# The second token tile of small experts as two column tiles, and slot rows loaded by SyncE's queue

## The diff under test

An expert with at most 192 rows is now a case of its own. Its second token tile holds at most 64 rows, and these are loaded twice, on partitions 0 to 63 and 64 to 127. In the down product that tile is computed as two products of 64 weight columns (the tokens) with 256 moving columns (one half of the output width each), the first into the PSUM partitions 0 to 63, the second into 64 to 127. Scaling and scatter of this tile take 256 columns on 128 partitions; the scatter addresses half rows by ids that the router now stores as well. The last width stays 192. The row loads move from ScalarE's queue to SyncE's, four loads per expert, each group issued behind the weights of the expert before. The core of the diff:

```diff
-WIDTHS = (CAP, 2 * P, 2 * P - 32, 2 * P - 64)
+HALF, DH = P // 2, D // 2
+WIDTHS = (CAP, 2 * P, 2 * P - 32, P + HALF)
...
         def by_load(eng, e, body):
             load = eng.value_load(t.load[0:1, ds(e, 1)], min_val=0, max_val=T)
             with eng.If(load > (CT - 1) * P):
-                body(CT)
+                body(CT, False)
             with eng.Else():
-                body(CT - 1)
+                with eng.If(load > P + HALF):
+                    body(CT - 1, False)
+                with eng.Else():
+                    body(CT - 1, True)
         def by_width(eng, e, body):
...
         @block.sync
         def _(sp):
-            with sp.Fori(0, E0 // 2) as j:
+            def load_weights(e, p):
+                sp.dma_start(wg[p][:, :, :], d["w_gate"][ds(e, 1), :, :, :].rearrange("o p c f -> (o p) c f")).then_inc(weights_in[p], 16)
+                sp.dma_start(wu[p][:, :, :], d["w_up"][ds(e, 1), :, :, :].rearrange("o p c f -> (o p) c f")).then_inc(weights_in[p], 16)
+                for k, (f, m) in enumerate(FT0):
+                    sp.dma_start(wd[p][0:m, k, :], d["w_down"][ds(e, 1), f:f + m, :].rearrange("o f d -> (o f) d")).then_inc(weights_in[p], 16)
+            def load_rows(e, p):
+                def rows(at, n):
+                    return d["slots"][ds(e * CAP + at, n), :]
+                def body(n, halved):
+                    sp.dma_start(xs[p][0:HALF, 1, :], rows(P, HALF)).then_inc(xs_in[p], 16)
+                    sp.dma_start(xs[p][HALF:P, 1, :], rows(P if halved else P + HALF, HALF)).then_inc(xs_in[p], 16)
+                    if n == CT:
+                        sp.dma_start(xs[p][:, 0, :], rows(0, P)).then_inc(xs_in[p], 16)
+                        sp.dma_start(xs[p][:, 2, :], rows(2 * P, P)).then_inc(xs_in[p], 16)
+                    else:
+                        sp.dma_start(xs[p][0:HALF, 0, :], rows(0, HALF)).then_inc(xs_in[p], 16)
+                        sp.dma_start(xs[p][HALF:P, 0, :], rows(HALF, HALF)).then_inc(xs_in[p], 16)
+                by_load(sp, e, body)
+            def next_weights(e, p):
+                sp.wait_ge(out_done, CT * (e + 1))
+                load_weights(e, p)
+            def next_rows(e, p):
+                sp.wait_ge(tp_ready, CT * (e - 1))
+                sp.sem_inc(rows_used, 1)
+                sp.wait_ge(meta_ready, 4 * (e - 1))
+                sp.sem_inc(rows_used, 1)
+                load_rows(e, p)
+            load_rows(0, 0)
+            load_weights(0, 0)
+            load_rows(1, 1)
+            load_weights(1, 1)
+            next_rows(2, 0)
+            with sp.Fori(1, E0 // 2 - 1) as j:
                 for p in range(2):
...
+                    next_weights(2 * j + p, p)
+                    next_rows(2 * j + p + 1, 1 - p)
+            next_weights(E0 - 2, 0)
+            next_rows(E0 - 1, 1)
+            next_weights(E0 - 1, 1)
         @block.gpsimd
         def _(pool):
+            half_rows = d["y"].rearrange("r (h c) -> (r h) c", h=2)
             def add_rows(e, p):
-                def body(n):
+                def body(n, halved):
                     pool.wait_ge(eo_ready, 2 + CT * (e + 1))
-                    pool.wait_ge(meta_ready, 2 * (e + 1))
+                    pool.wait_ge(meta_ready, 4 * (e + 1))
                     pool.sem_inc(adding, 1)
                     for s in range(n):
+                        if s == 1 and halved:
+                            pool.indirect_dma_start(out=half_rows, out_offset=bass.IndirectOffsetOnAxis(ap=back[p][:, s:s + 1], axis=0),
+                                                    in_=eo[p][:, s, 0:DH], in_offset=None, compute_op=ALU.add).then_inc(added, 16)
+                            continue
                         pool.indirect_dma_start(out=d["y"], out_offset=bass.IndirectOffsetOnAxis(ap=back[p][:, s:s + 1], axis=0),
                                                 in_=eo[p][:, s, :], in_offset=None, compute_op=ALU.add).then_inc(added, 16)
                     for s in range(n, CT):
...
         @block.scalar
         def _(act):
...
-            def load_rows(e, p):
-                def body(n):
-                    act.dma_start(xs[p][:, 0:n, :], d["slots"][ds(e * CAP, n * P), :].rearrange("(s p) d -> p s d", p=P)).then_inc(xs_in[p], 16)
-                by_load(act, e, body)
-            def reload(e, p):
-                act.wait_ge(meta_ready, 2 * (e + 1))
-                act.wait_ge(tp_ready, CT * (e + 1))
-                load_rows(e + 2, p)
...
             def take_meta(j, e, p):
-                def body(n):
-                    dve.wait_ge(xs_in[p], 16 * (j + 1))
+                def body(n, halved):
+                    dve.wait_ge(xs_in[p], 64 * (j + 1))
                     dve.tensor_copy(weight[p][:, 0:n], xs[p][:, 0:n, ds(e + WCOL, 1)].rearrange("p s o -> p (s o)")).then_inc(meta_ready, 1)
-                    dve.tensor_tensor(back[p][:, 0:n], xs[p][:, 0:n, IDCOL], t.spare_row[:, 0:n], ALU.max).then_inc(meta_ready, 1)
+                    if not halved:
+                        dve.tensor_tensor(back[p][:, 0:n], xs[p][:, 0:n, IDCOL], t.spare_row[:, 0:n], ALU.max).then_inc(meta_ready, 3)
+                        return
+                    dve.tensor_tensor(back[p][:, 0:1], xs[p][:, 0:1, IDCOL], t.spare_row[:, 0:1], ALU.max).then_inc(meta_ready, 1)
+                    for k in range(2):
+                        at = slice(HALF * k, HALF * (k + 1))
+                        dve.tensor_tensor(back[p][at, 1:2], xs[p][at, 1:2, IDCOL + 1 + k], t.spare_row[at, CT:CT + 1], ALU.max).then_inc(meta_ready, 1)
                 by_load(dve, e, body)
             def hidden_and_out(j, p, first=False, last=False):
...
                         dve.wait_ge(silu_ready, u + 1)
                         dve.tensor_tensor(h[p][0:m, k, 0:w], sg[q][0:m, 0:w], pu[q][0:m, 0:w], ALU.mult).then_inc(h_ready, 1)
-                def body(n):
-                    dve.wait_ge(meta_ready, 2 * (e + 1))
+                def body(n, halved):
+                    dve.wait_ge(meta_ready, 4 * (e + 1))
                     for s in range(n):
                         dve.wait_ge(out_done, 2 * CT + CT * e + s + 1)
+                        if s == 1 and halved:
+                            dve.tensor_scalar(eo[p][:, s, 0:DH], po[(CT * p + s) % 2][:, 0:DH], weight[p][:, s:s + 1], None, ALU.mult).then_inc(eo_ready, rest(n, s))
+                            continue
                         dve.tensor_scalar(eo[p][:, s, :], po[(CT * p + s) % 2][:, :], weight[p][:, s:s + 1], None, ALU.mult).then_inc(eo_ready, rest(n, s))
                 by_width(dve, e, hidden)
                 if not first:
...
             pe.sem_inc(xt_ready, 2)
             def transposes(j, e, p):
-                def body(n):
-                    pe.wait_ge(xs_in[p], 16 * (j + 1))
+                def body(n, halved):
+                    pe.wait_ge(xs_in[p], 64 * (j + 1))
                     for s in range(n):
                         pe.wait_ge(xt_ready, CT * e + s + 1)
...
                 by_width(pe, e, body)
             def down(e, p):
-                def body(n):
+                def body(n, halved):
                     pe.wait_ge(h_ready, 2 + NF * (e + 1))
                     for s in range(n):
                         pe.wait_ge(eo_ready, CT * e + s + 1)
                         for k, (f, m) in enumerate(FT0):
+                            if s == 1 and halved:
+                                for c in range(2):
+                                    mm = pe.matmul(po[(CT * p + s) % 2][HALF * c:HALF * (c + 1), 0:DH], h[p][0:m, k, P:P + HALF],
+                                                   wd[p][0:m, k, DH * c:DH * (c + 1)], start=(k == 0), stop=(k == NF - 1))
+                                continue
                             mm = pe.matmul(po[(CT * p + s) % 2][:, :], h[p][0:m, k, s * P:(s + 1) * P], wd[p][0:m, k, :], start=(k == 0), stop=(k == NF - 1))
                         mm.then_inc(out_done, rest(n, s))
                 by_load(pe, e, body)
...
-        "spare_row": (np.arange(CT)[None, :] * P + np.arange(128)[:, None]).astype(np.float32),
+        "spare_row": np.concatenate([np.arange(CT)[None, :] * P + np.arange(128)[:, None],
+                                     2 * (P + np.arange(128)[:, None] % HALF) + np.arange(128)[:, None] // HALF], 1).astype(np.float32),
         "spare_to": (np.arange(CT)[None, :] * P + np.arange(128)[:, None]).astype(np.uint32),
-        "row_ids": np.ascontiguousarray(np.broadcast_to((CAP + np.arange(TT)[None, :, None] * P + np.arange(128)[:, None, None]).astype(np.float32), (128, TT, RW - IDCOL))),
+        "row_ids": np.ascontiguousarray(((CAP + np.arange(TT)[None, :, None] * P + np.arange(128)[:, None, None]) * np.array([1, 2, 2, 0]) + np.array([0, 0, 1, 0])).astype(np.float32)),
...
```

(21 more changed lines are left out.)

## The program it belongs to

```python
B, S, D, E, F, FS = (4, 512, 512, 64, 352, 704)
...
topk_w, topk_idx = jax.lax.top_k(scores, TOP_K)      # TOP_K = 6
topk_w = topk_w / (topk_w.sum(-1, keepdims=True) + 1e-20)
...
buf = jnp.zeros((E, C, D), x.dtype).at[se, pos_c].add(jnp.where(valid[:, None], x[st], jnp.zeros((), x.dtype)))
g = jnp.einsum('ecd,efd->ecf', buf, w_gate)
u = jnp.einsum('ecd,efd->ecf', buf, w_up)
eo = jnp.einsum('ecf,edf->ecd', jax.nn.silu(g) * u, w_down)
gathered = eo[se, pos_c] * (sw * valid.astype(sw.dtype))[:, None]
y = jnp.zeros_like(x).at[st].add(gathered).reshape(B, S, D)
return y + _shared_swiglu(hidden_states, sh_gate, sh_up, sh_down)
```

## The kernel as it stood

| | |
|---|---|
| profiled execution, its own time | 2971.41 us |
| its span | 2969.7 us |
| PE busy, share of the span | 2705.7 us, 91% |
| DVE, ACT, POOL busy | 1281.7, 1039.0, 1172.7 us |
| first and last output scaling of the expert stage (start) | 460.1 and 1400.7 us |
| 500 to 1200 us: PE idle before the down product's instructions | 0.7 us |
| 1150 to 1300 us: PE busy, DMA share, GB/s | 149.20 of 150 us, 0.75, 223 |
| median from issue to landing, e_wg / e_wu / e_wd / e_xs | 4.3 / 6.3 / 8.1 / 6.9 us |

### Its profile

The page is one execution under the profiler, slowest core; times in us unless marked ns, Lnnn a source line. Parts: engine busy times, 40 slices in busy tenths (PEclk is TensorE's granted clock), DMA queues, the critical chain, the costliest instruction groups (busy, mean ns, idle before and its releaser), DMA issues. The chain is left out here.

```text
span 2969.7 us, 52469 instructions
## 1 busy us (share of the span) xinstructions
PE 2705.7 (91%) x15206; PEld 1853.8 (62%) x15207; DVE 1281.7 (43%) x3890; ACT 1039.0 (35%) x3134; POOL 1172.7 (39%) x1639
## 2 busy tenths in 40 slices
PE   7899979999999999998599998999999865999997
PEld 3464437777777767776476676766766552555554
DVE  5641111121111111111377878878778743333433
ACT  1120001111111111111288877777788810112211
POOL 1125702222322323222366766757757514122222
PEclk9989999999999999999799999999999955999999
DMA  6597627777777777775815516426335008354552
GB/s 246 208 418 302 254 74 212 224 225 223 242 216 222 238 200 220 223 228 144 234 57 120 140 43 140 120 62 141 87 69 143 2 2 301 117 172 162 179 191 76
DMA packets 211789, 510.66 MB, mean 172 GB/s; under 512 B 29284, under 2 KB 72548, under 8 KB 201376
## 3 DMA queue, kind: packets, MB, share of 16 engines
q1 hardware_dynamic: 153744, 361.44, 38.1%
q0 software_dynamic: 38032, 89.79, 11.8%
q10 hardware_dynamic: 19840, 57.32, 5.6%
HBM read 330.76 MB, written 184.52 MB: 174 GB/s over the span
## 5 line engine op out<-in xcount | busy, mean ns | idle before, releaser
L1175 POOL TENSOR_SCALAR q_prob<-q_prob,q_norm 128x256 f32<-128x256 f32 x1024 | 493.5, 500 | 307.8 <-DVE q_norm L1409 307.8
L762 POOL DMA_INDIRECT rows_added<-e_eo,e_back x129 | 200.0, 1551 | 732.6 <-DVE e_eo L862 693.2
L920 PE MATMUL e_po<-e_wd,e_h 128*128 128x512 f32 (+1 forms) x774 | 343.5, 593 | 1.2 <-issue 0.7
L368 PE MATMUL q_tps<-g_ident,q_prob 128*128 128x128 f32 x2048 | 279.0, 279 | 59.3 <-POOL q_prob L1175 57.9
L905 PE MATMUL e_pg<-e_xt,e_wg 128*128 128x224 f32 (+6 forms) x1536 | 312.3, 346 | 4.8 <-DVE e_h L856 3.4
L799 ACT ACTIVATE e_sg<-e_pg 128x192 f32<-128x192 f32 (+6 forms) x192 | 66.2, 347 | 714.9 <-PE e_pg L905 526.2
L908 PE MATMUL e_pu<-e_xt,e_wu 128*128 128x224 f32 (+6 forms) x1536 | 310.3, 345 | 0.0
L368 PEld LDWEIGHTS q_tps<-g_ident,q_prob 128*128 128x128 f32 x2048 | 220.6, 141 | 125.9 <-POOL q_prob L1175 106.6
L905 PEld LDWEIGHTS e_pg<-e_xt,e_wg 128*128 128x128 f32 (+1 forms) x1536 | 268.0, 182 | 49.3 <-issue 33.7
L1300 ACT ACTIVATE q_prob<-q_masked,q_ntop 128x256 f32<-128x256 f32 x512 | 256.3, 502 | 107.1 <-DVE q_ntop L1407 106.1
L908 PEld LDWEIGHTS e_pu<-e_xt,e_wu 128*128 128x128 f32 (+1 forms) x1536 | 267.0, 182 | 14.0 <-issue 1.3
(11 more groups left out here) (250 smaller groups left out, 4053.5 us busy)
## 6 DMA issues: line engine op xcount, KB each, us to landing
e_wg<-in_w_gate SPq DMA_DIRECT2D x64, 704.0 KB, 4.3
e_wu<-in_w_up SPq DMA_DIRECT2D x64, 704.0 KB, 6.3
expert_slots<-z_zero SPq DMA_DIRECT2D x32, 1160.0 KB, 30.0
e_xs<-expert_slots ACTq DMA_DIRECT2D x63, 580.0 KB, 6.9
e_wd<-in_w_down SPq DMA_DIRECT2D x128, 256.0 KB, 8.1
q_ks<-split SPq DMA_DIRECT2D x128, 256.0 KB, 5.5
x_wgu<-in_gate_up SPq DMA_DIRECT2D x15, 2048.0 KB, 9.3
split<-q_high SPq DMA_DIRECT2D x80, 256.0 KB, 2.7
```

The source lines that it names most:

```text
L368: mm = pe.transpose(psum[:, c * P:(c + 1) * P], src[:, c * P:(c + 1) * P], t.ident[:, :])
L762: pool.indirect_dma_start(out=d["y"], out_offset=bass.IndirectOffsetOnAxis(ap=back[p][:, s:s + 1], axis=0), in_=eo[p][:, s, :], in_offset= ...
L920: mm = pe.matmul(po[(CT * p + s) % 2][:, :], h[p][0:m, k, s * P:(s + 1) * P], wd[p][0:m, k, :], start=(k == 0), stop=(k == NF - 1))
L1175: pool.tensor_scalar(half, half, norm[(b * NU + u) % NN][:, k:k + 1], 1.0, ALU.mult, ALU.mult).then_inc(prob_ready, 1)
```

## Expected

The prediction took TensorE to set the pace in the expert stage. 36 us saved by paired column tiles, less 2 for the start and 1 for stalls, gave 33 us: 2938 us, range 2928 to 2957.

## Timing with the edit

Change in run time: +1.0%.

The kernel after takes 2998.62 us (median of 4 runs, 2995.51 to 3002.87) against 2970.66 us, a ratio of 1.0101 with a 95% interval of 1.008 to 1.0122: about 28 us slower. The profiled execution took 2996.83 us, its span is 2995.1 us.

What follows compares the result with a forecast made beforehand.

Steps and rivals of the forecast that it cites:

- TensorE sets the pace of the expert stage, 31 small experts: Expert stage: TensorE has no idle between down and next gate product; 13.8 us per 192-column expert, 31 of 64 experts.
- Pairs overlap, about 1.43 us for twelve: Small experts' second token tile: twelve 256-column instructions run in pairs, near 1.28 us plus about 0.15 us, instead of 2.58.
- The attention's four-way tiles: Attention's column tiles, cited as evidence of overlap: 32 instructions of 128 columns in 1.01 us, against a scaled 3.4 us.
- 1.15 us saved per small expert, 36 us in all: Down product of small experts: paired column tiles save about 1.15 us per expert, 31 times, 36 us.
- Stalls of 1 us: Expert stage: 1 us taken off the saving for stalls, as buffers allow several microseconds in runs of small experts.
- the loop that the prediction feared: Expert stage: scatter to released metadata 11.9 us, closing at 15.2 us, others near 13, against TensorE's 12.7 per small expert.
- The first weights, behind four row loads, start the stage 2 us later: Start of the expert stage: first weights queue behind four row loads, costing about 2 us.
- What comes behind the stage stays as it is: Code behind the first mixture: unwritten step; the forecast sum has no term for it.
- The way to slower that was named: Expert stage: 64-column tiles don't overlap, branch costs TensorE about 0.3 us in 64 experts, 19 us, 2990 us; slower: 0.05.

## Review

### Why the prediction missed

2938 us were forecast, within 2928 to 2957, 33 us less than before; 2998.62 us were measured, 28 us more than the 2970.66 before. The main cause of the outcome is one that no term of the sum named: the changed first mixture moves all later code of VectorE by 74 instructions, and at its new place the job loop of the second mixture, some 330 instructions, has to load instructions in each iteration. With 54 increments of an unused semaphore that move the loop on, and nothing else changed, the kernel after falls from 2998.6 to 2953.9 us; with 74 of them the kernel before rises from 2970.8 to 3022.1 us, and with 128 it stays at 2970.1. Freed of this loss the change gains 17 us, inside the forecast range but half of the 33 us forecast: 29 us saved by the tiles, less 9 us of stalls, less 3 us at the stage's start.

Point by point:

- **TensorE sets the pace of the expert stage, 31 small experts.** Right. The column-tile form counts 372 instructions, twelve for each of 31 experts.
- **Pairs overlap, about 1.43 us for twelve.** Right: 1.45 us. The attention's four-way tiles, 1.01 us for what scales to 3.4, were a good witness. The Trainium skill, "TensorEngine Tiling (Array Packing)", "When to Use Tiling", names two column tiles for 64 columns on the stationary side; the trace agrees, with 1.45 us against 2.58.
- **1.15 us saved per small expert, 36 us in all.** Too large. From one small expert's first down instruction to the next one's pass 12.90 us (740.29 to 753.19) where the kernel before had 13.83 (735.38 to 749.21, both ahead of a small expert): 0.93 us, as the full tile ahead of the pairs grew from 2.58 to 2.67 us and the gate product behind them from 1.30 to 1.40. That is 29 us for 31.
- **Stalls of 1 us.** Too small. From the first gate product to the last output scaling the stage takes 934.8 us against 954.5, 19.7 us less, so 9 us of the 29 went. The rows of TensorE and VectorE, after and then before, show the largest piece, at the expert behind the only one with three token tiles:

```profile
1092.39 0.17 DVE L870 COPY e_weight<-e_xs 128x2 f32 x1 [14.00 <-issue]
...
1096.14 2.87 PE L942 MATMUL e_pg<-e_xt,e_wg 128*96 128x192 f32 x8 [7.84 <-DVE e_h L890]
```

```profile
1105.53 0.17 DVE L842 COPY e_weight<-e_xs 128x2 f32 x1 [9.26 <-issue]
...
1109.71 2.87 PE L905 MATMUL e_pg<-e_xt,e_wg 128*96 128x192 f32 x8 [2.58 <-DVE e_h L856]
```

  TensorE had waited 2.58 us for VectorE there and now waits 7.84. VectorE comes late since it sat idle for 14.0 us (9.3 before) where its program waits for the scatters of the three tiles; the third of them was issued 7.5 us behind the second (6.6 before). No packet of the instruction queue falls into these waits. This is the loop that the prediction feared, in which an expert's scatters hold up the metadata of a later one on VectorE; it bites once, where one expert has an extra scatter, and not in runs of small experts. The rest of the 9 us was not isolated.
- **The first weights, behind four row loads, start the stage 2 us later.** Right in sign, a little small. From the stage's first instruction on VectorE, the clearing of `e_h`, to the first gate product pass 14.95 us instead of 12.00 (428.57 to 443.52, 434.23 to 446.23). The rows do come sooner, with the transposes at 5.4 instead of 8.7 us; but then TensorE waits for the first weights, 7.5 us instead of 1.4. That the first output scaling starts 2.2 us earlier by the clock of the execution says nothing against it, as this execution entered the stage 5.7 us sooner.
- **What comes behind the stage stays as it is.** This step failed, and it wasn't even written down: the sum ended with the first mixture, which puts everything behind it at nothing. In the second one the first to the last output scaling take 453.8 us against 406.3, 47 us more. VectorE waits up to 8.4 us at the loop's return and about 4 us ahead of a gate clamp. TensorE waits 36 us more at the gate products (41.1 against 4.7), and its granted clock is 0.93 from 2800 to 2900 us where it had been 1.00. With the loop moved on by 54 idle increments, the same distance is 409.0 us.
- **The way to slower that was named,** tiles that don't overlap and a branch that shows on TensorE, 2990 us in all, didn't occur: no gap stands between the tiles and the next product, and TensorE's idle time ahead of all down products is 3.1 us instead of 1.2, where 19 us had been feared. That the kernel did become slower is no support for it: the cost of the branch was its size in VectorE's program, not its time on TensorE.

What is shown is that the place alone decides, and that instruction packets of 8192 bytes come with the idle time: behind 2600 us there are 37 of them after, three before, and two with the loop moved on. That VectorE's waits are waits for these packets is inferred from this. The Trainium skill, "Runtime: NRT & Kernel Launch", "Instruction fetch mechanics", says that most engines hold 32 KiB, 512 instructions, in two blocks of 256, and that a taken branch to a block not held waits for its load. By that rule a loop of some 330 instructions fits at some places and not at others. The trace agrees in kind: the loop is harmless where it begins at instruction 4709 or 4837 of VectorE's program and costly at 4783. By the same figure a packet of 8192 bytes is 128 instructions. Where the blocks begin stays open, and so do their size on this queue and how many are held; three places can't decide it.

### What to carry to other kernels

A change that adds instructions to an engine moves every later loop of that engine. Before a result is put down to the change, compare the untouched stages, their idle time whatever releaser the profile names, and the packets of the instruction queues. Compare a stage from its own entry, not by the clock of the execution. If an untouched loop has slowed, move it with idle instructions in a wait, a few tens at a time, and check with a second shift that the instructions cost nothing; here this turned 1% slower into 0.6% faster. A shorter loop body might take away this dependence on all that stands ahead of it; that was not tried here.

### What was unexpected in the hardware

- A loop of some 330 VectorE instructions cost nothing extra where it began at instruction 4709 or 4837 of VectorE's program, and 45 to 51 us at 4783, at six returns, with four to six packets of 8192 bytes in each of the first five, some 5 us apart where they follow each other.
- The profile has no name for this wait. It was shown mostly under a store that had only ended at the right time (37.8 us at the loop's returns) and as "issue" (24.8 us ahead of gate clamps, which was 4.6 us before).
- A load queue moved from ScalarE to SyncE, behind 2 MB of weights, made no measurable difference in the total (ratio 1.0006). Counted from the stage's entry, its first transposes came sooner (5.9 instead of 8.7 us) and its first gate product later (15.3 instead of 12.0 us).
